# y's normalisation and modulation in two VectorE operations instead of one each on ScalarE, VectorE and GpSimd

### What does this kernel compute?

```python
xn = _ln(x, ln_w, ln_b)
q = softmax((xn @ Wq + bq).reshape(b, t, h, dh), axis=-1)
k = softmax((xn @ Wk + bk + (1.0 - src_mask) * -1000000.0).reshape(b, t, h, dh), axis=1)
v = ((xn @ Wv + bv) * src_mask).reshape(b, t, h, dh)
att = einsum('bnhd,bnhl->bhdl', k, v)
y = einsum('bnhd,bhdl->bnhl', q, att).reshape(b, t, d)
scale, shift = split((silu(emb) @ W_emb + b_emb)[:, None, :], 2, axis=2)
hh = _ln(y, ln2_w, ln2_b) * (1.0 + scale) + shift
hh = silu(hh) @ W_out + b_out
return x + hh
```

### What was edited?

ScalarE's `y_normalise` (y times rstd plus an offset) and GpSimd's `shifted` (plus the shift) go, and with them the two small operations that made the offset. VectorE's `scaled` (times the factor) becomes two operations with three operands: `centred` takes the mean off and multiplies by the factor, `modulated` multiplies by rstd and adds the shift. VectorE's order in the body and in the last batch changes with them.

```diff
                 nc.gpsimd.tensor_tensor(y_var[:, lanes], y_mv[:, lanes, 1], v_eps.to_broadcast([P, n]), ALU.add).then_inc(yvar_ready, 1)
-                nc.gpsimd.tensor_tensor(y_neg[:, lanes], y_mv[:, lanes, 0], minus_scale[:, lanes], ALU.mult).then_inc(yneg_ready, 1)
                 pool.wait_ge(yvar_ready, chains + 1)
...
                 nc.gpsimd.tensor_tensor(y_rstd[:, lanes], y_root[:, lanes], x_scale[:, lanes], ALU.mult).then_inc(yrstd_ready, 1)
-                pool.wait_ge(yneg_ready, chains + 1)
-                nc.gpsimd.tensor_tensor(y_off[:, lanes], y_root[:, lanes], y_neg[:, lanes], ALU.mult).then_inc(yrstd_ready, 1)
 
...
                 nc.gpsimd.tensor_tensor(x_split[:, t, LO], xhat[:, t, :], x_split[:, t, HI], ALU.subtract).then_inc(x0lo_ready, 1)
-
-            def shifted(j, t):
-                pool.wait_ge(scaled_ready, NT * j + t + 1)
-                nc.gpsimd.tensor_tensor(yhat[:, t, :], yhat[:, t, :], mod_all[:, 1, :], ALU.add).then_inc(mod_ready, 1)
 
...
                     rstd_of_x(2)
-                for t in range(NT):
-                    shifted(i - 1, t)
                 for f in range(NF):
...
 
-            def y_normalise(j, t):
-                if j == B - 1:
-                    act.wait_ge(yrstd_ready, 2 * j + 2 * (t // 2 + 1))
-                elif t == 0:
-                    act.wait_ge(yrstd_ready, 2 * j + 2)
-                nc.scalar.activation(yhat[:, t, :], yhat[:, t, :], ACT.Identity, scale=y_rstd[:, t:t + 1],
-                                     bias=y_off[:, t:t + 1]).then_inc(yhat_ready, 1)
-
             def half_tanh(j, t):
...
                     act.wait_ge(hlo_ready, NT * (j - 1) + t + 1)
-                if j == B - 1:
-                    act.wait_ge(lastmod_ready, t + 1)
-                else:
-                    act.wait_ge(mod_ready, NT * j + t + 1)
+                act.wait_ge(mod_ready, NT * j + t + 1)
                 nc.scalar.activation(h[:, t, :], yhat[:, t, :], ACT.Tanh, scale=tanh_scale).then_inc(tanh_ready, 1)
...
             def body(i):
-                for t in range(NT):
-                    y_normalise(i - 1, t)
                 if i == 1:
...
             for pair in ((0, 1), (2, 3)):
-                for t in pair:
-                    y_normalise(B - 1, t)
                 for t in pair:
...
 
-            def scaled(j, t):
+            def centred(j, t):
+
                 if t == 0:
                     dve.wait_ge(mod_loaded, 16 * (j + 1))
-                dve.wait_ge(yhat_ready, NT * j + t + 1)
-                nc.vector.tensor_tensor(yhat[:, t, :], yhat[:, t, :], mod_all[:, 0, :], ALU.mult).then_inc(scaled_ready, 1)
+                dve.wait_ge(ymv_ready, NT * j + t + 1)
+                nc.vector.scalar_tensor_tensor(out=yhat[:, t, :], in0=yhat[:, t, :], scalar=y_mv[:, t, 0:1], in1=mod_all[:, 0, :],
+                                               op0=ALU.subtract, op1=ALU.mult).then_inc(centred_ready, 1)
+
+            def modulated(j, t):
+
+                dve.wait_ge(centred_ready, NT * j + t + 1)
+                dve.wait_ge(yrstd_ready, j + 1 if j < B - 1 else j + t // 2 + 1)
+                nc.vector.scalar_tensor_tensor(out=yhat[:, t, :], in0=yhat[:, t, :], scalar=y_rstd[:, t:t + 1], in1=mod_all[:, 1, :],
+                                               op0=ALU.mult, op1=ALU.add).then_inc(mod_ready, 1)
 
...
                 early, further = more and i > 1, i + 2 < B
+                centred(i - 1, 0)
+                centred(i - 1, 1)
                 k_out(i, 0)
+                centred(i - 1, 2)
+                centred(i - 1, 3)
                 if early:
                     x_low(i + 1, 0)
-                scaled(i - 1, 0)
                 k_out(i, 1)
+                k_biases(i, 0)
                 if early:
                     x_low(i + 1, 1)
-                k_biases(i, 0)
-                scaled(i - 1, 1)
-                scaled(i - 1, 2)
+                modulated(i - 1, 0)
+                modulated(i - 1, 1)
                 k_out(i, 2)
...
                     x_low(i + 1, 2)
-                scaled(i - 1, 3)
+                modulated(i - 1, 2)
                 k_out(i, 3)
                 k_biases(i, 1)
+                modulated(i - 1, 3)
                 if early:
...
 
-            def modulated(t):
-                scaled(last, t)
-                dve.wait_ge(scaled_ready, NT * last + t + 1)
-                nc.vector.tensor_tensor(yhat[:, t, :], yhat[:, t, :], mod_all[:, 1, :], ALU.add).then_inc(lastmod_ready, 1)
-
             for pair in ((0, 1), (2, 3)):
...
                     y_moment(last, t)
-            modulated(0)
-            modulated(1)
+            centred(last, 0)
+            centred(last, 1)
+            modulated(last, 0)
+            modulated(last, 1)
             result(last - 1, 1, LOW)
...
             silu(last, 1)
-            modulated(2)
-            modulated(3)
+            centred(last, 2)
+            centred(last, 3)
+            modulated(last, 2)
+            modulated(last, 3)
             result(last - 1, 2, LOW)
```

More of the change, by code:

```diff
@@ L119, in attention_kernel @@
         x_neg, x_off = sb("x_neg", [P, NT]), sb("x_off", [P, NT])
-        y_neg, y_off = sb("y_neg", [P, NT]), sb("y_off", [P, NT])
         minus_scale = sb("minus_scale", [P, NT])
@@ L198, in attention_kernel @@
         att_ready, attlo_ready = sem("att_ready"), sem("attlo_ready")
-        y_ready, ystat_ready, ymv_ready, yhat_ready = (sem(n) for n in ("y_ready", "ystat_ready", "ymv_ready", "yhat_ready"))
+        y_ready, ystat_ready, ymv_ready = (sem(n) for n in ("y_ready", "ystat_ready", "ymv_ready"))
         h_ready, res_ready = sem("h_ready"), sem("res_ready")
@@ L207, in attention_kernel @@
         tanh_ready, hhi_ready = sem("tanh_ready"), sem("hhi_ready")
-        scaled_ready, mod_ready, lastmod_ready = sem("scaled_ready"), sem("mod_ready"), sem("lastmod_ready")
+        centred_ready, mod_ready = sem("centred_ready"), sem("mod_ready")
         ident_clear, ident_ready, const_ready = sem("ident_clear"), sem("ident_ready"), sem("const_ready")
@@ L215, in attention_kernel @@
             sem(n) for n in ("xvar_ready", "xneg_ready", "xroot_ready", "xrstd_ready"))
-        yvar_ready, yneg_ready, yroot_ready, yrstd_ready = (
-            sem(n) for n in ("yvar_ready", "yneg_ready", "yroot_ready", "yrstd_ready"))
+        yvar_ready, yroot_ready, yrstd_ready = (
+            sem(n) for n in ("yvar_ready", "yroot_ready", "yrstd_ready"))
         def xlo_count(n, t):
```

### What does the profiler show before the change?

How to read it: one execution, slowest core, us unless ns; L and a number is a source line. 1 busy time by engine, 2 the same in 40 slices (tenths; PEclk the granted TensorE clock), 3 DMA queues, 4 the chain that set the end, 5 groups by cost and what they waited for, 6 DMA issues and landing times.

```text
span 849.4 us, 13613 instructions
## 1 busy us (share of the span) xinstructions
PE 786.2 (93%) x4723; PEld 399.9 (47%) x4723; DVE 722.8 (85%) x1342; ACT 530.4 (62%) x1216; POOL 471.6 (56%) x504
## 2 busy tenths in 40 slices
PE   3779598999999899999999999999999999999976
PEld 1234445545454545545454544545454545555542
DVE  5498898898989889898989889898988899887884
ACT  2155587477575857577576857577576857584652
POOL 2033477565566565665666555655666555655832
PEclk9898799999999999999999999999999999999998
DMA  8932756687667677676658667576657766473635
GB/s 315 283 75 44 196 92 124 158 149 174 126 169 134 135 152 143 161 149 172 119 147 161 141 150 143 161 149 168 121 148 159 139 155 142 113 149 87 125 51 149
DMA packets 296781, 123.76 MB, mean 146 GB/s; under 512 B 272044, under 2 KB 272760, under 8 KB 296712
## 3 DMA queue, kind: packets, MB, share of 16 engines
q1 hardware_dynamic: 294816, 117.28, 62.9%
q10 hardware_dynamic: 1896, 5.61, 1.7%
HBM read 38.90 MB, written 16.84 MB: 66 GB/s over the span
## 4 chain that ended last, share of the span: by engine, by line
PE 71%; DVE 14%; ACT 5%; DMA 4%; issue 3%; SPq 1%; POOL 1%; DVEq 0%; ACTq 0%; POOLq 0%
PE bank L1087 69%; ACT q L578 2%; DMA qT<-kq_split 1%; DVE v_lo L851 1%; DMA h<-in_L_cond_Wk 1%; DVE yhat L858 1%; SPq L236 1%; PE bank L1156 1%; DVE y_stats L915 1%; DVE yhat L912 1%; DVE xh_split L690 1%; DMA xT<-xh_split 1%; DVE kT L833 1%; ACT kq_split L580 1%; DVE q_max L870 1%
## 5 line engine op out<-in xcount | busy, mean ns | idle before, releaser
L1087 PE MATMUL bank<-wo_hi,hT 128*128 128x512 f16 x512 | 157.5, 384 | 5.8 <-DMA hT<-xh_split 5.8
L1087 PE MATMUL bank<-wv_hi,xT 128*128 128x512 f16 x512 | 156.8, 383 | 0.0
L1087 PE MATMUL bank<-wq_hi,xT 128*128 128x512 f16 x512 | 155.4, 379 | 0.0
L578 ACT ACTIVATE q<-q,q_bias 128x64 f32<-128x64 f32 x512 | 128.8, 333 | 24.6 <-DVE q_bias L872 24.2
L1087 PE MATMUL bank<-xT,wk_hi 128*128 128x512 f16 x480 | 142.9, 379 | 0.0
L416 POOL TENSOR_TENSOR kq_split<-q,kq_split 128x512 f16<-128x512 f32 x64 | 74.1, 1158 | 101.9 <-ACT kq_split L580 101.9
L404 POOL TENSOR_TENSOR yhat<-yhat,mod_all 128x512 f32<-128x512 f32 x60 | 88.0, 1477 | 53.5 <-DVE yhat L858 53.5
L412 POOL TENSOR_TENSOR kq_split<-kT,kq_split 128x512 f16<-128x512 f32 x64 | 80.4, 1265 | 61.0 <-ACT kq_split L565 60.8
L408 POOL TENSOR_TENSOR xh_split<-h,xh_split 128x512 f16<-128x512 f32 x64 | 80.1, 1261 | 56.4 <-ACT xh_split L553 56.4
L534 ACT ACTIVATE yhat<-yhat,y_off,y_rstd 128x512 f32<-128x512 f32 x64 | 46.9, 802 | 88.3 <-POOL y_off L389 88.3
L1087 PE MATMUL bank<-wo_lo,hT 128*128 128x512 f16 x256 | 98.2, 384 | 0.0
(11 more groups left out here) (179 smaller groups left out, 1566.2 us busy)
## 6 DMA issues: line engine op xcount, KB each, us to landing
xin<-in_x SPq DMA_DIRECT2D x15, 1024.0 KB, 5.5
out<-xin SPq DMA_DIRECT2D x15, 1024.0 KB, 4.9
mod_all<-mod_rows_scratch SPq DMA_DIRECT2D x16, 512.0 KB, 4.3
mask_raw<-in_mask_BxSx_fk SPq DMA_DIRECT2D x15, 256.0 KB, 5.3
xin<-in_L_cond_W_emb ACTq DMA_DIRECT2D x2, 1024.0 KB, 16.8
xin<-in_x SPq DMA_DIRECT2D x4, 256.0 KB, 3.7
h<-in_L_cond_Wk SPq DMA_DIRECT2D x4, 256.0 KB, 9.2
yhat<-in_L_cond_Wq ACTq DMA_DIRECT2D x1, 1024.0 KB, 12.0
```

Source lines behind the costliest of these rows:

```text
L578: nc.scalar.activation(head, head, ACT.Exp, bias=q_bias[:, t, e:e + 1]).then_inc(qexp_ready, 1)
L1087: last = nc.tensor.matmul(dst, left, right, start=(n == 0), stop=(n == len(pairs) - 1))
```

### How fast was the old version?

| | |
|---|---|
| median of 3 runs | 848.56 us |
| profiled execution: its time, its span | 851.19 us, 849.4 us |
| TensorE (PE) busy | 786.2 us, 93% |
| VectorE (DVE) busy | 722.8 us, 85% |
| ScalarE (ACT) busy | 530.4 us, 62% |
| GpSimd (POOL) busy | 471.6 us, 56% |
| mean granted TensorE clock | 0.975 of full speed |
| chain that ended last, by engine | PE 71%, DVE 14%, ACT 5%, DMA 4%, issue 3%, POOL 1% |

### What was expected?

The prediction took TensorE to set the pace in the middle batches, with VectorE closest to making it wait. From 848.6 us it took 1 us (last batch) and 0.4 us (first batches): about 847.2 us, range 843.5 to 851.0.

### Did it help?

Run time went down by 1.4%.

The kernel after takes 836.62 us (median of 4 runs, 835.86 to 838.90) against 848.61 us before (4 runs, 846.68 to 850.09). The ratio is 0.9861, with a 95% interval from 0.9838 to 0.9884: 12 us faster.

The account below looks back on a forecast made before the run.

Parts of the forecast that it names:

- TensorE sets the pace of the middle batches and does not wait there: Middle batches: the chain of waits is 98.8% TensorE's matmuls, so VectorE's earlier finish changes nothing there.
- VectorE ends its k work about 0.5 us earlier: Each batch: about 2.3 us of added VectorE work against a 2.8 us wait at the head that gets filled.
- that sum: VectorE per batch: added operations, about 2.3 us, set against the filled 2.8 us wait, so about 0.5 us earlier.
- VectorE's wait at the head of each batch: Batch head: VectorE's 2.8 us wait for GpSimd's small operations and ScalarE's normalisation, read from the last batch, filled by centring.
- The added operations: VectorE: 128 new operations at 0.75 us replace 64 multiplies at 0.93 us, 36 us more, about 2.3 us per batch.
- lighter: Last batch: lighter interference on VectorE's other operations, partly reaching TensorE; counted with the 0.5 us as about 1 us gained.
- At the very end nothing comes off: End of kernel, 823.62 to 826.36: VectorE does four operations of like length before the result, before and after.
- 1 us for this batch: Last batch: the chain runs through VectorE, so some of its earlier finish reaches TensorE, about 1 us gained.
- 0.4 us for the first batches: First batches: 0.4 us taken off the kernel's time.
- The slower side: Middle batches: new operations take 0.94 us, VectorE falls 1 us behind in each, about 855 us; slower by over 0.5%: 0.09.

### Why was the prediction wrong?

The main cause of the 12 us: in each middle batch of the kernel before, TensorE waited for VectorE, and the change made VectorE early enough. VectorE's stretch from `result` of one batch's last tile (the output product scaled and added to x) to the fourth `v_low` of the next (the last float16 low part of v, which TensorE's attention products need) took 34.49 us, 1.04 us more than fits beside TensorE's work; after the change it takes 32.32 us, and the batch shrinks from 47.83 us to 46.80 us. Over the eleven batch lengths from the third batch to the fourteenth that is 11.3 us.

The steps of the prediction, one by one:

- TensorE sets the pace of the middle batches and does not wait there. This is the step that failed. The chain of waits had 98.8% of its time on matmuls and 1.4% on "issue", with no releaser named, and the prediction passed over that. It was a pause of 0.79 us per batch, and the matmul behind it began 0.11 us after VectorE's fourth `v_low` had ended. The proof that it was a wait and that VectorE's lateness stood behind it: when GpSimd's additions alone were left out, with TensorE's program unchanged, the pauses were gone and the kernel took 832.48 us against 850.24 us; when one multiplication alone was moved behind the second `k_biases` (the small operations that end VectorE's k work) it took 836.31 us against 848.78 us.
- VectorE ends its k work about 0.5 us earlier. The direction was right, the size was not: the way to the second `k_biases` became 2.17 us shorter. Two terms of that sum were as forecast in kind. VectorE's wait at the head of each batch, for the chain of rstd and ScalarE's normalisation, ended: 1.6 us in the middle batches (I had taken 2.8 us from the last batch and counted all of it as VectorE's wait, though a `k_out`, the reading of k from PSUM, lies in it and, in the middle batches, an `x_low`, the low part of x, too). The added operations were priced well, 0.76 us each measured against 0.75 us; since the program moved one of the eight behind the `k_biases`, three more lie on that way, about 2.0 us (0.66 us from one to the next).
- The missing term: GpSimd's additions also held up VectorE's other operations. I priced the multiplication at its average of 0.93 us, hold-ups in it, and let the others only be "lighter". They stood on the way as well: `x_low` took 1.31 and 1.10 us, and two operations on 128 x 2 elements 0.66 and 1.08 us; with the additions left out these took 0.69 us and 0.16 us. (One multiplication took 1.75 us, but 1.65 us without the additions too, beside another GpSimd operation.) Leaving the additions out shortened the stretch by 2.57 us, and the wait was 1.59 us, together 4.16 us; the change brought 2.17 us, so by subtraction 1.99 us went to the added operations, which agrees with three times 0.66 us.
- At the very end nothing comes off. From the last mean to the result behind the four operations it was so: 823.55 to 826.36 us before, 809.22 to 811.98 us after. But the last batch as a whole ended 3.0 us sooner: VectorE reached `attention_low` (the low part of the attention result) sooner, so that TensorE began on y 7.62 us instead of 9.30 us behind the first attention product (1.7 us; with the wait at the head put back it was 9.10 us again); 0.6 us came off up to the last output products; and these with the stores took 0.7 us less, the products at a mean granted clock of 0.84 instead of 0.79 of full speed. The forecast had 1 us for this batch. It also had 0.4 us for the first batches, with no reason given; the traces show 0.2 us lost there.
- The slower side: VectorE falls behind and TensorE waits for part of it, 855 us. The mechanism exists, and from the first it was at work. With four additions that nothing reads put back on GpSimd in the kernel after, VectorE's stretch was 35.09 us and the kernel took 859.52 us.

Which part of the change did it? VectorE needed 1.04 us and got 2.17. Each of the two reliefs was necessary at the price of the added operations: with the wait at the head put back the kernel after took 847.82 us, with four GpSimd additions put back 859.52 us, against 850.24 us of the kernel before. The reordering was not: with the old order of the k work the kernel after took 838.25 us against 849.24 us. And the exchange was not the only way: the moved multiplication alone gave 836.31 us with every operation left on its old engine.

The hold-up itself, in the timeline of the kernel before (start us, us, engine line op; both engines):

```profile
451.02 1.10 DVE L690 TENSOR_TENSOR xh_split<-xhat,xh_split 128x512 f16<-128x512 f32 x1
452.04 1.75 DVE L858 TENSOR_TENSOR yhat<-yhat,mod_all 128x512 f32<-128x512 f32 x1
453.71 0.74 DVE L833 CUSTOM_DVE_ANT_0 kT<-bank,mask_add,scal 128x512 f32<-128x512 f32 x1
453.87 1.27 POOL L404 TENSOR_TENSOR yhat<-yhat,mod_all 128x512 f32<-128x512 f32 x1 [0.63 <-DVE yhat L858]
...
454.50 0.66 DVE L840 TENSOR_TENSOR k_max<-k_max,bk_col 128x2 f32<-128x2 f32 x1
455.10 1.16 POOL L412 TENSOR_TENSOR kq_split<-kT,kq_split 128x512 f16<-128x512 f32 x1
455.19 1.08 DVE L842 TENSOR_TENSOR k_bias<-bk_shift,k_max 128x2 f32<-128x2 f32 x1
```

and the same two small operations in the kernel after:

```profile
448.08 0.08 DVE L807 DVE_READ_ACCUMULATOR2_ANT k_max<- 128x1 f32 x1
448.19 0.16 DVE L814 TENSOR_TENSOR k_max<-k_max,bk_col 128x2 f32<-128x2 f32 x1
448.39 0.16 DVE L816 TENSOR_TENSOR k_bias<-bk_shift,k_max 128x2 f32<-128x2 f32 x1
```

Before, the first small operation ends at 455.16 us, the addition beside it at 455.14 us; the second ends at 456.27 us, GpSimd's `k_low` beside it at 456.26 us. Each ends with the GpSimd operation that it stands beside. `k_out` (`kT<-bank`), with its data from PSUM, keeps its 0.74 us beside the same addition. The Trainium skill's page "SBUF — State Buffer", section "SBUF: two separate sides", says that a VectorE operation with two SBUF inputs and a GpSimd operation that reads SBUF take one port pair in turn, for whole instructions. The trace agrees: 0.66 and 1.08 us instead of 0.16 us for operations of 128 x 2 elements.

Left open: why the second batch takes 52.6 us between attention products after the change and 50.8 us before; no run isolates it. Nor does one isolate why TensorE waits 1.3 to 1.5 us for the DMA of the turned q in the fifth batch of the kernel before, of the one with the moved multiplication and of the one with the old order, and not in that of the kernel after. That the last 0.7 us come from the granted clock is read from the profile and was not tested.

### What carries over to other kernels?

A chain that is 98.8% one engine's work is not proof that this engine sets the pace: look at the first instruction behind each small pause, find in the program what it waits for, and see what ended just ahead of it; then measure how much the other engine is over or under the limit. Close the loop in numbers (13.24 + 34.49 + 0.11 = 47.84 us): here every change of the stretch was then worth its full size down to the limit and nothing beyond, unless TensorE came to wait for something else, as for the turned q when the fourth `v_low` was moved ahead. Price work that moves away from GpSimd by what it holds up on VectorE, in operations that the change does not touch too, and try the order of the operations before moving them between engines.

### What did the runs show of the hardware?

A small VectorE operation with two SBUF inputs can last until the GpSimd operation beside it ends: 1.08 us for 128 x 2 elements, 0.16 us alone. GpSimd is slowed in turn: the small addition at the head of its chain for rstd took 0.20 us in the last batch before the change, with `k_out` beside it, and 0.57 us in a middle batch of the kernel after, where `centred` runs beside it (on average over fifteen batches 0.20 and 0.55 us):

```profile
777.48 0.20 POOL L382 TENSOR_TENSOR y_var<-y_mv,scal 128x4 f32<-128x4 f32 x1 [3.12 <-DVE y_mv L919]
```

```profile
438.13 0.57 POOL L380 TENSOR_TENSOR y_var<-y_mv,scal 128x4 f32<-128x4 f32 x1 [4.06 <-DVE y_mv L902]
```
